# Loading x by indirect transfers of GpSimd, with the first statistics waiting part by part

## The diff under test

The four 1 MB loads of x leave SyncE. GpSimd makes a table of row numbers (128 x 32 integers, row t*128+p) with one `iota`, waits for it, and issues 32 indirect transfers, each of which fetches the 128 rows of one tile by one column of the table. Eight semaphores count the arrivals, four tiles each; the statistics of the first stage wait for one of them ahead of tile 0, 4, 8 and so on. SyncE now only issues the load of the identity in the first block and doesn't wait there.

```diff
-def layernorm_stats(g, st, x, tiles, sem):
+def layernorm_stats(g, st, x, tiles, sem, arrived=None):
...
         for t in range(tiles):
+            if arrived and t % g.x_group == 0:
+                dve.wait_ge(arrived[t // g.x_group], g.x_signal)
             nc.vector.bn_stats(stats[:, t, :], x[:, t, :]).then_inc(stats_done, 1)
...
-        loaded, stored = g.sem("x_loaded"), g.sem("x_stored")
-        x_dram = args["L0_attn_x"].rearrange("b (t p) d -> p (b t) d", p=P)
+        g.x_group = 4
+        arrived = [g.sem(f"x_arrived{n}") for n in range(tiles // g.x_group)]
+        loaded, stored = g.sem("ident_loaded"), g.sem("x_stored")
+        x_rows = args["L0_attn_x"].rearrange("b l d -> (b l) d")
+        row_of = ctx.enter_context(nc.sbuf_tensor("row_of", [P, tiles], mybir.dt.int32))
+        numbered = g.sem("rows_numbered")
...
                 sp.dma_start(g.ident[:], consts["identity"]).then_inc(loaded, 16)
-                for h in halves:
-                    sp.dma_start(x[:, h, :], x_dram[:, h, :]).then_inc(loaded, 16)
-                sp.wait_ge(loaded, 16 * (1 + len(halves)))
-
-        g.wait_constants = lambda eng: eng.wait_ge(loaded, 16 * (1 + len(halves)))
+
+            @block.gpsimd
+            def _(pool):
+                nc.gpsimd.iota(row_of[:], [[P, tiles]], base=0, channel_multiplier=1).then_inc(numbered, 1)
+                pool.wait_ge(numbered, 1)
+                for n, landed in enumerate(arrived):
+                    for t in range(n * g.x_group, (n + 1) * g.x_group):
+                        nc.gpsimd.indirect_dma_start(x[:, t, :], None, x_rows,
+                                                     bass.IndirectOffsetOnAxis(row_of[:, t:t + 1], 0)).then_inc(landed, 16)
+
+        g.x_signal = 16 * g.x_group
+        g.wait_constants = lambda eng: eng.wait_ge(loaded, 16)
...
-            kinds[kind](g, x, tiles, f"s{n}_{kind}")
+            kinds[kind](g, x, tiles, f"s{n}_{kind}", *([arrived] if n == 0 else []))
```

More of the change, by code:

```diff
@@ L203, in chained, with ffn0 @@
     return chain
-def ffn0(g, x, tiles, name):
+def ffn0(g, x, tiles, name, arrived=None):
     nc = g.nc
@@ L252, in ffn0 @@
         down_done, resid_done = sem("down_done"), sem("resid_done")
-        mv, rstd, rstd_done, ln_vector, ln_gpsimd = layernorm_stats(g, st, x, tiles, sem)
+        mv, rstd, rstd_done, ln_vector, ln_gpsimd = layernorm_stats(g, st, x, tiles, sem, arrived)
         logits_done, rt_vector, rt_tensor, rt_scalar = router_pass(
```

## The computation

```python
x = L0_attn_x                                          # (2, 2048, 256) float32
x = x + 0.5 * L0_ffn(layernorm(x), ...)                # 16 experts, top 4, and a shared one
x = x + L0_attn(layernorm(x), ...)                     # a recurrence over the rows
x = x + 0.5 * L0_ffn(layernorm(x), ...)
x = x + 0.5 * L1_ffn(layernorm(x), ...)                # 8 experts, top 2
x = x + L1_attn(layernorm(x), ...)                     # state-space layer
x = x + 0.5 * L1_ffn(layernorm(x), ...)

def layernorm(x):
    m, v = mean(x, -1), var(x, -1)
    return (x - m) / sqrt(v + 1e-5)
```

## Baseline

| what | value |
|---|---|
| median of 2 runs | 4320.55 us (4320.43 to 4320.67) |
| profiled execution, its own time | 4320.19 us |
| profiled execution, its span | 4318.4 us |
| mean granted TensorE clock | 0.801 |
| TensorE matmul busy | 3381.8 us (78%) |
| VectorE busy | 2438.5 us (56%) |
| ScalarE busy | 1027.0 us (24%) |
| GpSimd busy | 675.4 us (16%) |

### One profiled run, no edit

One profiled execution on the slowest core, in us unless ns is written; L12 is line 12 of the kernel. 1 busy time (PEld: TensorE's weight loads), 2 busy tenths in 40 slices (PEclk: granted clock), 3 DMA queues, 4 the chain that ended last, 5 costly groups with the idle time before them and its releaser, 6 DMA issues. The chain is left out here.

```text
span 4318.4 us, 112218 instructions
## 1 busy us (share of the span) xinstructions
PE 3381.8 (78%) x44172; PEld 2863.1 (66%) x44172; DVE 2438.5 (56%) x6628; ACT 1027.0 (24%) x1889; POOL 675.4 (16%) x989
## 2 busy tenths in 40 slices
PE   4999999466666665665558999997896787787698
PEld 3899999455555555555447999997675566665576
DVE  6444444466666666676554444444774566666476
ACT  1222222222222221221012222221102333333100
POOL 3000000312111111111130000000101444444100
PEclk9999999666665665666559999997896777878699
DMA  3000000000000000000020000000000000000001
GB/s 105 1 0 0 0 0 0 16 3 4 4 3 4 4 3 4 4 3 3 3 67 1 0 0 0 0 0 20 0 0 21 1 0 0 0 0 0 20 0 39
DMA packets 42877, 35.82 MB, mean 8 GB/s; under 512 B 5354, under 2 KB 42106, under 8 KB 42530
## 3 DMA queue, kind: packets, MB, share of 16 engines
q1 hardware_dynamic: 42530, 30.74, 2.4%
HBM read 26.54 MB, written 4.19 MB: 7 GB/s over the span
## 5 line engine op out<-in xcount | busy, mean ns | idle before, releaser
L388 DVE TENSOR_TENSOR s_ffn_hT_lo<-s_ffn_hT_ps,s_ffn_hT_hi 128x512 fp32r<-128x512 f32 (+1 forms) x320 | 204.3, 639 | 685.4 <-ACT s_ffn_hT_hi L338 685.4
L414 DVE SCALAR_TENSOR_TENSOR s_ffn_hidden<-s_ffn_up_ps,s_ffn_combine,s_ffn_silu 128x128 f32<-128x128 f32 x1024 | 288.6, 345 | 97.8 <-PE s_ffn_up_ps L450 95.2
L450 PE MATMUL s_ffn_out_ps<-s_ffn_down_hi,s_ffn_hT_hi 128*128 128x256 f32 x1152 | 325.1, 282 | 3.2 <-DVE s_ffn_hT_lo L388 3.2
L450 PE MATMUL s_ffn_out_ps<-s_ffn_down_hi,s_ffn_hT_lo 128*128 128x256 f32 x1152 | 326.3, 283 | 0.0
L348 ACT ACTIVATE s_ffn_silu<-s_ffn_gate_ps 128x512 f32<-128x512 f32 (+1 forms) x320 | 177.9, 556 | 623.5 <-PE s_ffn_gate_ps L450 623.5
L450 PE MATMUL s_ffn_out_ps<-s_ffn_down_lo,s_ffn_hT_hi 128*128 128x256 f32 x1152 | 325.9, 283 | 0.0
L665 DVE SCALAR_TENSOR_TENSOR x<-s_ffn_y_ps,s_ffn_combine,x 128x256 f32 (+1 forms) x512 | 247.9, 484 | 112.2 <-PE s_ffn_y_ps L706 75.3
L450 PE MATMUL s_ffn_up_ps<-s_ffn_up_hi,s_ffn_xT_hi 128*128 128x512 f32 (+1 forms) x640 | 263.9, 412 | 0.0
L338 ACT CAST s_ffn_hT_hi<-s_ffn_hT_ps 128x512 fp32r<-128x512 f32 (+1 forms) x320 | 174.3, 545 | 363.0 <-PE s_ffn_hT_ps L463 363.0
L450 PE MATMUL s_ffn_gate_ps<-s_ffn_gate_hi,s_ffn_xT_hi 128*128 128x512 f32 (+1 forms) x640 | 242.9, 380 | 2.0 <-DVE s_ffn_xT_lo L382 2.0
L450 PE MATMUL s_ffn_up_ps<-s_ffn_up_hi,s_ffn_xT_lo 128*128 128x512 f32 (+1 forms) x640 | 238.4, 373 | 0.0
(11 more groups left out here) (353 smaller groups left out, 8272.8 us busy)
## 6 DMA issues: line engine op xcount, KB each, us to landing
x<-in_L_attn_x_dram SPq DMA_DIRECT2D x4, 1024.0 KB, 9.3
s_ffn_staged<-n_L_ffn_expert_gate_dram SPq DMA_DIRECT2D x16, 256.0 KB, 4.1
s_ffn_staged<-in_L_ffn_expert_up_dram SPq DMA_DIRECT2D x16, 256.0 KB, 4.7
s_ffn_staged<-n_L_ffn_expert_down_dram SPq DMA_DIRECT2D x8, 512.0 KB, 5.9
s_ffn_staged<-in_L_ffn_expert_w_dram SPq DMA_DIRECT2D x16, 256.0 KB, 4.4
out_dram<-x SPq DMA_DIRECT2D x4, 1024.0 KB, 8.6
s_ssd_w_in<-in_L_attn_W_in_dram SPq DMA_DIRECT2D x2, 640.0 KB, 5.1
s_ffn_staged<-n_L_ffn_shared_gate_dram SPq DMA_DIRECT2D x4, 128.0 KB, 2.0
```

The lines of the kernel that those rows point to most:

```text
L388: nc.vector.tensor_tensor(hT_lo[:, b, 0:w], hT_ps[:, 0:w], hT_hi[:, b, 0:w].bitcast(F32), ALU.subtract).then_inc(hlo_done, 1)
L414: h = nc.vector.scalar_tensor_tensor(hidden[:, u % 2, cols], up_ps[u % 2][:, cols], combine[:, bass.ds(t, 1), e], silu[:, u % 2, cols], AL ...
L450: mm = nc.tensor.matmul(out, l[s], r[m], start=(start and k == 0 and j == 0), stop=(stop and k == n - 1 and j == 2))
```

## A guess before measuring

The prediction took the kernel's start to be bound by the load of x. 32 issues at 1.2 us (38 us) plus 2 us end the block at about 40 us instead of 16: +24 to +28 us, 4347 us, range 4328 to 4372.

## Measured

Run time went up by 0.63%.

The changed kernel takes 4347.51 us (median of 2 runs, 4347.05 to 4347.97) against 4320.55 us: ratio 1.0063, 95% interval [1.0047, 1.008], which is 27 us (20 to 35). The profiled execution took 4347.97 us, with a span of 4346.1 us.

A forecast was written before the change was run, and what follows sets the result against it.

The forecast's parts named there:

- the gathers hold the block and the statistics gain no overlap: First block: it lasts until GpSimd has issued all 32 gathers; the statistics' 10.55 us gain no overlap with the load.
- The last tiles were expected to land 2 us behind the last issue: End of the load: the last four tiles may land 2 us late, covered by 9 us of statistics of 28 tiles.
- everything behind the block moves back as one: After the first block: statistics, GpSimd's factor at 28.9 us and weights all move back, nothing won back, +24 to +28 us.
- The price of an issue: GpSimd in the first block: 1.2 us per gather, for making 128 row addresses from the table; 32 take 38 us.
- The sum: First block: 38 us of issues and 2 us for start and table, so it ends at about 40 us, not 16.
- the stated +24 to +28: Whole run: the delay in us from the first block's later end, giving 4347 us.
- The price of a gather named for a slowing of over 2%: GpSimd's issue in the first block: over 3.2 us each needed to be slower by over 2%, chance 0.05.
- The way to an end that isn't slower: First block: GpSimd's queue hands gathers on, the block ends at once, statistics end at about 18 instead of 26.7 us: 4312 us.

## Afterwards

### Why the prediction was right in its time, and where a step missed

The main cause: x now waits for GpSimd to issue 32 gathers one after the other, 1.25 us each, and nothing of the first stage starts before the last is out. The first stage starts at 45.07 us instead of 16.16, and the run is 27 us (20 to 35) longer. With the same 32 tiles and waits issued by SyncE as plain transfers (0.47 us each) the ratio to the kernel before was 1.0003 [0.9993, 1.0012]; with 16 gathers, and the other 16 tiles issued by SyncE, the stage started at 24.36 us, and with 64 gathers of half the rows at 84.50 us.

Point by point:

- **That the gathers hold the block and the statistics gain no overlap** was right. The statistics ran in one piece, 10.54 us against 10.55, from the block's end on. The last tiles were expected to land 2 us behind the last issue, under the statistics of the others; a gather landed 2.6 to 2.9 us after its issue began, so the last had landed at 43.3 to 43.6 us, even before the statistics began.
- **That everything behind the block moves back as one** was right: GpSimd's first layer norm operation from 28.92 to 57.82 us, the first expert product from 106.79 to 135.76. Of these 29.0 us, 28.1 were left at the start of the second stage (788.7 to 816.7).
- **The price of an issue**, estimated at 1.2 us, was 1.25, so 32 took 40.0 us instead of 38. The reason behind the estimate was wrong: it put the time down to the 128 row addresses that each gather makes. 64 gathers of 64 rows took 1.21 us each, so 64 rows more cost 0.04 us. The price is nearly fixed per issue, and the indirect form makes 0.71 us of it: plain transfers issued by GpSimd from the same place came 0.54 us apart.
- **The sum lacked a term**: it had the block end with the last issue, "at about 40 us". From the end of the last gather's record to the start of the stage 3.4 us passed: 1.65 us to the first issue, 40.0 us of issues and these make 45.07 us, a delay of 28.9 us. An end at 40 instead of 16 us is +24; no term stands for the rest of the stated +24 to +28, out of which 4347 was taken. That it came within 1 us (4347.51 measured) is partly luck: the sum itself gives 4344.5 us, the margin stood in for the missing term, and the spans of the two profiled executions differ by 27.7 us, about 1 us less than the delay at the start. That 1 us isn't the gathers' doing as far as is shown: with the plain transfers of SyncE the first expert product came 0.6 us later than before and the second stage 0.4 us earlier. The price of a gather named for a slowing of over 2%, 3.2 us, comes to 3.1 by the same sum.
- **The way to an end that isn't slower**, a block that ends at once with the statistics following the arrivals to 4312 us, was built with the same gathers issued inside the first stage. The stage started at 1.60 us, and the time was still 14 us (10 to 20) over the kernel before, ratio 1.0033 [1.0022, 1.0045]: GpSimd's first layer norm operation came 10 us earlier than in the changed kernel (47.83 against 57.82), and the statistics of the last four tiles began only at 44.2 us, when these had landed. The prediction priced this way with a load as fast as before, 18 us; the issues forbid that.

The Trainium skill's page "DMA: Bandwidth & Descriptors" says under "Anatomy of one DMA — SWDGE (gpsimd) path" that descriptor generation is a small cost and that many descriptors can be emitted before more of them cost more. The traces agree as far as more rows stand for more descriptors (1.21 us for 64 rows, 1.25 for 128); the issue as a whole, 1.25 us, wasn't small where 32 of them stand in a row.

The same page of the Trainium skill, under "SWDGE vs HWDGE vs iDMA", gives plain transfers to SyncE or ScalarE and irregular ones to GpSimd. This case agrees: the rows of x are in order, so the gathers do a plain transfer's work, at 1.25 us against SyncE's 0.47 for the same tile.

What stays open: what passes between GpSimd's last record and the start of the stage. It took 2.8 us after 16 gathers, 3.4 after 32, 5.6 after 64 and 4.2 after 32 plain transfers of GpSimd, but 0.5 us after the last of 32 plain transfers issued by SyncE (16.30 to 16.78), so it goes with GpSimd's transfers; no record shows what it is. It grows with the number of gathers, isn't proportional to it, and outlasts the last landing (40.70 + 2.7 = 43.4 us with 32 gathers).

### What to carry to other kernels

Price a load that is cut up by its issues before its bytes: tiles x pace of the issuing engine, laid beside the time that the same bytes took, here 40 us of issues against the 16 us in which the block before was over. A wait in parts, here eight waits for four tiles each, wins only if what comes before it ends early: look for the point at which the waiting engine may start at all. And once it may start, look at the pace of the arrivals, which was 5 us for four tiles with 1.4 us of work where the gathers were issued inside the first stage.

### What the runs showed of the hardware that wasn't expected

- A gather's price hardly goes by its rows: halving the rows of each took 0.04 of 1.25 us off, so that 64 gathers of half the size moved the first stage from 45.07 to 84.50 us.
- With the same gathers issued inside the first stage, SyncE's weight loads ran beside the first of them, and a gather's landing took up to 6.3 us instead of 2.9 (median 2.7 in both). That the weight loads caused it wasn't tested apart. The view of that line in that kernel:

```profile
DMA to landing us min/median/max: 2.6/2.7/6.3
```

- TensorE's pace steps up soon after the first expert product, at a time that differs between runs by up to 3 us. The 128x512 products first start 0.43 us apart (512 columns in 0.43 us are 1.2 GHz, the lower of its two levels) and then 0.23 us apart (2.2 GHz, near the upper, 2.4). Timeline of TensorE in the kernel before:

```profile
106.79 0.77 PE L450 MATMUL s_ffn_gate_ps<-s_ffn_gate_hi,s_ffn_xT_hi 128*128 128x512 f32 x1 [1.01 <-DVE s_ffn_xT_lo L382]
...
112.04 0.61 PE L450 MATMUL s_ffn_gate_ps<-s_ffn_gate_hi,s_ffn_xT_hi 128*128 128x512 f32 x1
112.47 0.42 PE L450 MATMUL s_ffn_gate_ps<-s_ffn_gate_lo,s_ffn_xT_hi 128*128 128x512 f32 x1
112.72 0.39 PE L450 MATMUL s_ffn_gate_ps<-s_ffn_gate_hi,s_ffn_xT_lo 128*128 128x512 f32 x1
112.95 0.40 PE L450 MATMUL s_ffn_gate_ps<-s_ffn_gate_hi,s_ffn_xT_hi 128*128 128x512 f32 x1
```

and in the changed kernel:

```profile
135.76 0.77 PE L452 MATMUL s_ffn_gate_ps<-s_ffn_gate_hi,s_ffn_xT_hi 128*128 128x512 f32 x1 [1.01 <-DVE s_ffn_xT_lo L384]
...
138.89 0.63 PE L452 MATMUL s_ffn_up_ps<-s_ffn_up_lo,s_ffn_xT_hi 128*128 128x512 f32 x1
139.31 0.56 PE L452 MATMUL s_ffn_up_ps<-s_ffn_up_hi,s_ffn_xT_lo 128*128 128x512 f32 x1
139.71 0.40 PE L452 MATMUL s_ffn_up_ps<-s_ffn_up_hi,s_ffn_xT_hi 128*128 128x512 f32 x1
139.94 0.40 PE L452 MATMUL s_ffn_up_ps<-s_ffn_up_lo,s_ffn_xT_hi 128*128 128x512 f32 x1
```

  The step comes 5.7 us after the first product before, 4.0 us after it in the changed kernel, with the same 1.0 us of idle time ahead of the first product; that is worth 0.7 us to the changed kernel. In the five other runs it came 2.7 to 5.7 us after the first product, in no order of the delay of the first stage: 2.7 us with 32 plain transfers of GpSimd, 3.5 with 64 gathers, 5.7 with 16. So nothing shows that the change moved it. The granted clock reads 1.00 in the 100 us from the first product on in both kernels, so that column doesn't show the step.
